# Seven products per block with partial sums that are copied between PSUM banks, in both matrix products of a feed-forward layer

## The diff under test

Both layers now compute their seven products with shared partial sums. The four results lie in banks A, B, C and D; product 1 opens A, and after it the bank is copied to B; products 6 and 7 go on top of B, which is copied to C after 6 and to D after 7; products 2, 3 and 4 are accumulated onto A, C and D. Product 5 (E) is apart and belongs to B and C. In the first layer VectorE makes the three copies, ScalarE copies E to SBUF (`esb`), VectorE adds it to B and C in PSUM, and the GELU reads PSUM. In the second ScalarE makes the copies, and VectorE adds five banks to the output tiles, E to two half rows at once. Sums of inputs fall from five to four in each set, each now built from the one before it. The hidden values of pair `P` + 2 are loaded once all seven products of `P` are done, where before four of them sufficed. The lines added, cut:

```diff
...
+    def fbank(R, which):
+        return {"A": 0, "C": 1, "D": 4, "E": 4, "B": 5}[which] + R % 2 * 2
...
+    def order7(P):
+        return (1, 2, 5, 6, 7, 3, 4) if P == 0 else (1, 5, 6, 2, 7, 3, 4)
...
+    def obank(P, which):
+        return (0, 1, 2, 3, 6, 7)[(5 * P + "AEBCD".index(which)) % 6]
...
+    def taken(P, which):
+        if P == 0:
+            return "AFEBCD".index(which) + 1
+        return 5 * P + 1 + "EABCD".index(which) + 1
...
+            bA, bB, bC, bD = (bank(fbank(R, x)) for x in "ABCD")
+            e = esb[:, R % 2 * 512:(R % 2 + 1) * 512]
+            v.wait_ge(pe_f, 7 * R + 1)
...
+            v.tensor_copy(bB, bA).then_inc(v_k, 1)
+            v.wait_ge(pe_f, 7 * R + 3)
+            v.tensor_copy(bC, bB).then_inc(v_k, 1)
+            v.wait_ge(pe_f, 7 * R + 5)
+            v.wait_ge(a_s, R + 1)
+            v.tensor_copy(bD, bB).then_inc(v_k, 1)
+            v.tensor_tensor(bB, bB, e, ALU.add).then_inc(v_c, 1)
+            v.wait_ge(pe_f, 7 * R + 6)
+            v.tensor_tensor(bC, bC, e, ALU.add).then_inc(v_c, 1)
...
+            for g in (1, 0):
+                first = fbank(R, "AD"[g])
+                if g == 1:
+                    a.wait_ge(pe_f, 7 * R + 7)
+                a.wait_ge(v_c, 2 * R + 2 - g)
+                for q in range(2):
...
+                    w = ps8[:, first:first + 2, q * 256:(q + 1) * 256].rearrange("p i (a c) -> p a i c", a=2)
...
+            a.wait_ge(pe_f, 7 * R + 2)
+            if R >= 2:
+                a.wait_ge(v_c, 2 * (R - 1))
+            a.activation(esb[:, R % 2 * 512:(R % 2 + 1) * 512], bank(fbank(R, "E")), AF.Copy).then_inc(a_s, 1)
...
+        def fork(P, name, src, dst, free):
+
+            a.wait_ge(pe_o, done(P, name))
+            if P > 0:
+                a.wait_ge(v_o, taken(P - 1, free))
+            else:
+                a.wait_ge(pe_p, 1)
+            a.activation(bank(obank(P, dst)), bank(obank(P, src)), AF.Copy).then_inc(a_k, 1)
...
+        load_h(2)
+        for P in range(2 * NG):
+            fork(P, 1, "A", "B", "E")
+            fork(P, 6, "B", "C", "B")
+            fork(P, 7, "B", "D", "C")
+            if 1 <= P and P + 2 < 2 * NG:
+                load_h(P + 2)
...
+        def pair(R, which, w, x, fresh=False):
+
+            u = R % 8
+            for q in range(2):
+                f = 2 * u + q
+                for j in range(4):
+                    k = t.matmul(bank(fbank(R, which))[:, q * 256:(q + 1) * 256], w[:, j, f * 128:(f + 1) * 128], x[:, j, :],
+                                 start=fresh and q == 0 and j == 0, stop=j == 3, skip_group_check=True)
+            k.then_inc(pe_f, 1)
...
+                for b in (1, 3, 7):
+                    k = t.matmul(bank(b), ident[:], w1s[:, 0:512], start=True, stop=True)
+                k.then_inc(pe_p1, 1)
...
             if R >= 2:
...
+                t.wait_ge(a_g, 4 * (R - 1))
+            pair(R, "A", w1q(0, 0), bq(i, 0, 0, xnt), True)
             if R == 0:
                 t.wait_ge(a_h, NFT)
+            pair(R, "E", w1sum(0), bsum(i, 0), True)
+            t.wait_ge(v_k, 3 * R + 1)
+            pair(R, "B", w1sum(1), bsum(i, 1))
+            pair(R, "A", w1q(0, 1), bq(i, 1, 0, xnt))
             if i == 1:
+                t.wait_ge(v_df, u + 1)
+            t.wait_ge(v_k, 3 * R + 2)
+            pair(R, "B", w1q(1, 0), bq(i, 0, 1, xnt16))
+            pair(R, "C", w1sum(2), bq(i, 1, 1, xnt))
+            t.wait_ge(v_k, 3 * R + 3)
+            pair(R, "D", w1q(1, 1), bsum(i, 2))
...
+        def product(P, name, a, b, va, vb, fs=range(16)):
+
+            which = {1: "A", 2: "A", 3: "C", 4: "D", 5: "E", 6: "B", 7: "B"}[name]
+            out = bank(SPARE if (P, name) == (0, 2) else obank(P, which))
+            fresh = name in (1, 5) or (P, name) == (0, 2)
...
+            elif name == 1:
+                if P == 1:
+                    t.wait_ge(v_o, taken(0, "F"))
+                elif P > 1:
+                    t.wait_ge(v_o, taken(P - 2, "D"))
+            elif name == 5:
+                if P > 0:
+                    t.wait_ge(v_o, taken(P - 1, "A"))
+            elif (P, name) == (0, 2):
+                t.wait_ge(a_g, 4 * NR)
+            elif name in (6, 2):
+                t.wait_ge(a_k, 3 * P + 1)
+            elif name in (7, 3):
+                t.wait_ge(a_k, 3 * P + 2)
             else:
+                t.wait_ge(a_k, 3 * P + 3)
             for f in fs:
+                k = t.matmul(out, a(f), b[:, f, :], start=fresh and f == 0, stop=f == 15 and P < 2, skip_group_check=True)
...
+            p1 = (h(0, 0), w2q(0, 0), xq(0, 0), wq4(0, 0))
+            p2 = (h(0, 1), w2q(1, 0), xq(0, 1), wq4(1, 0))
+            p3 = (hsum(2), w2q(1, 1), xsum(2), wq4(1, 1))
+            p4 = (h(1, 1), w2sum(2), xq(1, 1), wsum(2))
+            p5 = (hsum(0), w2sum(0), xsum(0), wsum(0))
+            p6 = (hsum(1), w2sum(1), xsum(1), wsum(1))
+            p7 = (h(1, 0), w2q(0, 1), xq(1, 0), wq4(0, 1))
...
+                product(P, 1, *p1, range(14))
+                t.wait_ge(a_g, 4 * NR)
+                for which in "BCD":
+                    k = t.matmul(bank(obank(0, which)), ident[:], w2q(1, 1)[:, 0, :], start=True, stop=True)
+                k.then_inc(pe_p, 1)
+                product(P, 1, *p1, range(14, 16))
+                product(P, 2, *p2)
+                t.wait_ge(v_hx, 4)
+                product(P, 5, *p5)
+                values(0)
+                product(P, 6, *p6)
+                values(1)
...
+                product(P, 1, *p1)
                 if P == 1:
                     values(2)
+                t.wait_ge(v_hx, 4 * P + 4)
+                product(P, 5, *p5)
+                if P == 1:
+                    values(3)
+                product(P, 6, *p6)
+                product(P, 2, *p2)
+            product(P, 7, *p7)
+            product(P, 3, *p3)
+            product(P, 4, *p4)
     blk = ctx.enter_context(nc.Block())
     blk.sync(sync_prog)
...
+            else:
+                if P == 1:
+                    attention(k0, taken(P - 1, "D"))
+                    v.wait_ge(v_v, k0 + 1)
+                take_both(P)
+                if P == 1:
+                    attention(k1, taken(P, "E"))
+                    v.wait_ge(v_v, k1 + 1)
+                    wv_sums(range(3, 4))
+                if more:
+                    hsums(P + 1, 0)
+                    hsums(P + 1, 1)
+                take(P, "A", k1, 0)
+                if more:
+                    hsums(P + 1, 2)
+                    hsums(P + 1, 3)
+                take(P, "B", k0, 1)
+                if more:
+                    xv(P + 1)
+                take(P, "C", k1, 1)
+                take(P, "D", k0, 0)
...
+            o = xo2[P % 2].rearrange("p (k c) -> p k c", k=2)[:, :, 512:1024]
+            v.tensor_tensor(o, o, bank(obank(P, "E")).unsqueeze(1).to_broadcast([128, 2, 512]), ALU.add).then_inc(v_o, 1)
```

More of the change, by code:

```diff
@@ L168, in bank @@
         return ps[:, b * 512:b * 512 + w]
+    ps8 = ps[:].rearrange("p (b c) -> p b c", b=8)
     def bank16(b):
@@ L205, in build_program @@
     pe_o = sem("pe_o")
[L206 to L209, removed]
+    pe_f = sem("pe_f")
+    pe_p1 = sem("pe_p1")
+    pe_p = sem("pe_p")
     a_own = sem("a_own")
@@ L223, in build_program @@
     a_g = sem("a_g")
+    a_k = sem("a_k")
     v_own = sem("v_own")
@@ L249, in build_program @@
     v_c = sem("v_c")
+    v_k = sem("v_k")
     p_add = sem("p_add")
@@ L412, in h2, with done @@
         return t.rearrange("p (k t i c) -> p k t i c", k=2, t=4, i=2)
-    def adds(m):
-        return 12 * (m // 7) + (2, 4, 5, 6, 8, 10, 12)[m % 7]
-    OBANK = (6, 0, 1, 2, 3, 7)
+    def order7(P):
+        return (1, 2, 5, 6, 7, 3, 4) if P == 0 else (1, 5, 6, 2, 7, 3, 4)
+    def done(P, name):
+        return 7 * P + order7(P).index(name) + 1
+    def obank(P, which):
+        return (0, 1, 2, 3, 6, 7)[(5 * P + "AEBCD".index(which)) % 6]
+    SPARE = 7
+    def taken(P, which):
+        if P == 0:
+            return "AFEBCD".index(which) + 1
+        return 5 * P + 1 + "EABCD".index(which) + 1
     def sync_prog(sp):
@@ L507, in sync_prog @@
         sp.wait_ge(d_xs, 16 * NG)
-        sp.wait_ge(pe_w, NR)
+        sp.wait_ge(pe_f, 7 * (NR - 1) + 3)
         load_xo(0)
         load_xo(1)
-        sp.wait_ge(pe_x, NR)
+        sp.wait_ge(pe_f, 7 * (NR - 1) + 6)
         load_xv(0)
@@ L587, in pool_prog @@
         gp.wait_ge(v_dot, NT)
-        gp.wait_ge(v_df, 16)
+        gp.wait_ge(v_df, 8)
         gp.wait_ge(v_fin, 2)
@@ L596, in pool_prog @@
             load_wv(j)
-        w2_sums = ((w2sum(1), w2q(1, 0), w2q(1, 1), ALU.add), (w2q(1, 0), w2q(1, 0), w2q(0, 0), ALU.subtract),
-                   (w2sum(2), w2q(0, 0), w2q(1, 1), ALU.add), (w2sum(0), w2q(0, 0), w2q(0, 1), ALU.add),
-                   (w2q(0, 1), w2q(0, 1), w2q(1, 1), ALU.subtract))
+        w2_sums = ((w2sum(0), w2q(0, 1), w2q(0, 0), ALU.subtract), (w2sum(1), w2q(1, 1), w2sum(0), ALU.subtract),
```

(203 more changed lines are left out.)

80 lines of the change are left out of this document (16 added, 64 removed).

## What the kernel has to compute

```python
def _L0_attn_ref(X, Wq, bq, Wk, bk, Wv, bv):
    Q = X @ Wq + bq
    K = X @ Wk + bk
    V = X @ Wv + bv
    dk = jnp.sqrt(jnp.asarray(D_OUT, dtype=X.dtype))
    S_ = jnp.einsum('bqd,bkd->bqk', Q, K)
    S_ = jnp.tril(S_) / dk
    A = jax.nn.softmax(S_, axis=2)
    out = jnp.einsum('bqk,bql->bql', A, V)
    return out
def _L0_ffn_ref(x, W1, b1, W2, b2):
    def _ternary(w):
        scale = jnp.maximum(jnp.mean(jnp.abs(w)), 1e-08)
        w_t = jnp.clip(jnp.round(w / scale), -1.0, 1.0)
        return w + jax.lax.stop_gradient(w_t - w)
    h = jnp.einsum('bsd,fd->bsf', x, _ternary(W1)) + b1
    h = jax.nn.gelu(h, approximate=False)
    out = jnp.einsum('bsf,df->bsd', h, _ternary(W2)) + b2
    return out

# x: 16 x 4096 x 1024 fp32; W1: 4096 x 1024; W2: 1024 x 4096
x = L0_attn_X
xn = _layernorm(x, axis=-1)
x = x + _L0_attn_ref(xn, Wq, bq, Wk, bk, Wv, bv) + _L0_ffn_ref(xn, W1, b1, W2, b2)
```

## The kernel as it stood

| | |
|---|---|
| time, median of 3 (lowest, highest) | 2544.1 us (2541.31, 2544.94) |
| span of the profiled execution | 2541.0 us |
| spans of the eight cores | 2532.3 to 2541.0 us |
| TensorE matmul busy | 2503.7 us, 99% of the span |
| VectorE, ScalarE, GpSimd busy | 1854.7, 941.1, 468.7 us |
| first layer's rounds | 120, from 824.1 to about 1558 us |
| TensorE busy, 2000 to 2500 us | 500.00 of 500.00 us |
| VectorE busy, 2000 to 2500 us | 367.03 us |
| mean granted TensorE clock by core | 0.998 to 1.000 |

### Profiler output for the unedited kernel

How to read it: one execution, slowest core, us unless ns; L and a number is a source line. 1 busy time by engine, 2 the same in 40 slices (tenths; PEclk the granted TensorE clock), 3 DMA queues, 4 the chain that set the end, 5 groups by cost and what they waited for, 6 DMA issues and landing times.

```text
span 2541.0 us, 42930 instructions; the slowest of 8 cores (2532.3 to 2541.0 us)
## 1 busy us (share of the span) xinstructions
PE 2503.7 (99%) x15506; PEld 1490.9 (59%) x15588; DVE 1854.7 (73%) x2700; ACT 941.1 (37%) x1717; POOL 468.7 (18%) x349
## 2 busy tenths in 40 slices
PE   7999999999999999999999999999999999999999
PEld 3545445544444888888888886444444444444444
DVE  4755776678678777777777777877777777777774
ACT  3676666554444666666666663000000000000000
POOL 0011120001220664421131110111111111111110
PEclk9999999999999999999999999999999999999999
DMA  9666874343333422322222233455454555455441
GB/s 265 199 197 199 240 202 151 127 133 123 114 119 119 142 101 113 121 101 100 117 111 107 100 109 104 148 151 157 157 169 159 161 162 162 159 163 173 154 160 63
DMA packets 104368, 369.27 MB, mean 145 GB/s; under 512 B 11440, under 2 KB 27840, under 8 KB 90592
## 3 DMA queue, kind: packets, MB, share of 16 engines
q1 hardware_dynamic: 64448, 227.99, 26.8%
q0 software_dynamic: 21280, 73.50, 10.3%
q10 hardware_dynamic: 18432, 65.02, 8.2%
HBM read 251.09 MB, written 117.47 MB: 145 GB/s over the span
## 4 chain that ended last, share of the span: by engine, by line
PE 95%; DMA 3%; DVE 1%; issue 1%; ACTq 0%; ACT 0%; SPq 0%; POOL 0%; DVEq 0%; POOLq 0%
PE ps L1267 29%; PE ps L1340 28%; PE ps L1161 18%; PE ps L1148 9%; PE ps L1348 7%; PE ps L1260 2%; DMA out<-w2s 1%; PE ps L1128 1%; PE ps L1170 1%; DMA w2s<-wkt 1%; PE ps L1321 1%; DMA w1s<-rrd 0%; ACTq L1013 0%; DVE w1s L900 0%; DVE w2s L853 0%
## 5 line engine op out<-in xcount | busy, mean ns | idle before, releaser
L1161 PE MATMUL ps<-xnt,r 128*128 128x512 bf16 (+3 forms) x2252 | 466.0, 361 | 2.3
L1267 PE MATMUL ps<-xnt,w1s 128*128 128x256 f16 x3840 | 458.4, 273 | 0.0
L1267 PEld LDWEIGHTS ps<-xnt,w1s 128*128 128x128 fp8e4 x3840 | 375.7, 98 | 43.5
L1267 PE MATMUL ps<-xnt,w2s 128*128 128x256 bf16 (+1 forms) x2880 | 353.6, 273 | 0.0
L1161 PEld LDWEIGHTS ps<-xnt,r 128*128 128x128 bf16 x2304 | 216.8, 98 | 222.0
L663 DVE TENSOR_REDUCE r<-ps 128x1 f32<-128x512 f32 (+3 forms) x288 | 183.5, 643 | 167.7 <-PE ps L1161 164.1
L1091 ACT ACTIVATE r<-r,b1l 128x512 f16<-128x512 f32 x472 | 301.1, 718 | 0.0
L1267 PEld LDWEIGHTS ps<-xnt,w2s 128*128 128x128 fp8e4 x2880 | 281.8, 98 | 32.8
L814 DVE TENSOR_TENSOR r<-ps,xnt 128x1024 f32<-128x1024 f32 x120 | 146.9, 1224 | 156.6 <-PE ps L1267 156.6
L985 ACT ACTIVATE ps<-ps,r 128x512 f32<-128x512 f32 (+3 forms) x288 | 179.9, 625 | 156.0 <-DVE r L663 155.3
L1148 PE MATMUL ps<-xnt,r 128*128 128x512 bf16 x1002 | 222.4, 379 | 2.7 <-ACT xnt L1008 1.5
(11 more groups left out here) (136 smaller groups left out, 3133.2 us busy)
## 6 DMA issues: line engine op xcount, KB each, us to landing
hs<-r SPq DMA_DIRECT2D x60, 1024.0 KB, 3.8
r<-x SPq DMA_DIRECT2D x93, 512.0 KB, 6.3
xnt<-xs SPq DMA_DIRECT2D x30, 1024.0 KB, 5.9
w1s<-hs ACTq DMA_DIRECT2D x60, 512.0 KB, 6.6
r<-hs ACTq DMA_DIRECT2D x60, 512.0 KB, 6.6
w2s<-x SPq DMA_DIRECT2D x35, 512.0 KB, 4.8
w2s<-w1t POOLq DMA_DIRECT2D x32, 512.0 KB, 8.3
xs<-xnt SPq DMA_DIRECT2D x16, 1024.0 KB, 4.9
```

Source lines behind the costliest of these rows:

```text
L1161: m = t.matmul(b, qt[:, o:o + 128], xnt[:, c * 4096 + j * 512:c * 4096 + j * 512 + w], start=j == 0, stop=j == NJ - 1)
L1267: k = t.matmul(bank(b)[:, h * 256:(h + 1) * 256], w[:, j, f * 128:(f + 1) * 128], x[:, j, :], start=j == 0, stop=j == 3)
```

## A guess before measuring

TensorE was taken to bound the kernel everywhere. 2544.1 us plus 90 us of first-layer stalls minus 4 us at the turn between the layers gave 2630 us, range 2596 to 2662 us; slower by over 0.2% had 0.93.

## Measured

The kernel now needs 4.0% more time.

The kernel takes 2645.0 us where it took 2544.5: 1.0399 times the time before, 95% interval 1.0384 to 1.0413. Ratios here rest on executions in which no die was disturbed; over these alone the medians are 2544.1 and 2645.0 us.

The account below looks back on a forecast made before the run.

Parts of the forecast that it names:

- removed work frees nothing: Both layers: VectorE's removed additions, four of 1.22 us a first-layer round, lay under the matmuls, so dropping them gains no time.
- ScalarE's copies in the second layer hide: Second layer: ScalarE's copies have a whole product of over 3 us to hide in.
- The price of a first-layer stall: First layer: each copy overruns its 0.87 us window, stalling 0.20 to 0.31 us; 360 stalls of about 0.25 us, 90 us.
- The rival, a plain copy in 0.4 us or less: First layer: all three copies fit, stalls vanish, 2541 us; no own chance, within 0.2% had 0.03, faster 0.04.
- The reductions at 643 ns: VectorE's reductions from PSUM, cited as agreeing that a copy with a PSUM operand gets no doubled rate.
- The turn between the layers: Between the layers: the 2.3 us wait for hidden sums should shrink, as last results skip two additions; 4 us back.
- The wait that was to stay: Turn between the layers: the 4.8 us wait was to stay unchanged.

## Looking back

### Why the prediction was right, and where its sum was off

The forecast was slower, 2630 us with a range of 2596 to 2662; the kernel took 2645.0.

**The main cause.** In each of the 120 rounds of the first layer TensorE waits three times for VectorE to copy a PSUM bank. One product of eight matmuls, 0.87 us, is all that lies between the end of the product that fills the bank and the start of the one that needs the copy made. Counted from the start of that hiding product, the copy starts after 0.34 us (0.27 for the middle one), lasts 0.70 us, and TensorE goes on 0.14 us after it: 1.18 us (1.11 for the middle one). The stalls are 0.31, 0.25 and 0.31 us, the round grows from 6.11 to 6.97 us, and 0.86 x 120 = 103 us is the loss; a core compared with itself lost 104.2 us in that stage. Three runs leave no other cause of that size. With every copy and product kept, but two products of the next round put between so that at least 1.75 us hides each copy, the kernel took 2541.1 us, 0.9997 times the kernel before. With half of each copy left out (0.43 us each, the products in their old order) it took 2551.6 us. With the first layer put back as it was and the second as changed it took 2542.8 us.

**That removed work frees nothing: right.** VectorE's four additions of 1.22 us a round and most of its half-width additions in the second layer went; with the copies and additions that came for them, its busy time is 282 us lower. They lay under TensorE, which had run through both stages almost without a gap. No run gave any of it back in the kernel's time: with both layers changed and the stalls hidden the kernel is 0.9997 times the kernel before, and with the second layer's part alone 1.0002 times. At most it has a share in the 2.5 us that the turn and the second layer gave (below), which is not shown.

**That ScalarE's copies in the second layer hide: right.** Each has 3.45 us or more of matmuls to hide in, against 0.58 us of copying. TensorE has no wait for them in the changed kernel.

**The price of a first-layer stall: right in kind, added up too low.** The forecast put a stall at 0.20 to 0.31 us, 0.25 in the middle, and 360 stalls at 90 us. Its own terms give more: 0.34 us to the start of the copy, 0.64 to 0.68 us of copying, 0.05 us for the signal and 0.11 us for the weight load, less the 0.87 us that hides them, are 0.27 to 0.31 us. The middle, 0.29 us, makes 104 us, which is what the first layer lost. So the low end of the stall was mis-added, and that is where the 14 us went. Against the measurement the terms miss a little, and it is luck that the misses cancel. The start, 0.34 us, held for the two copies behind two waits, but the middle one, behind one wait, started after 0.27. The copy was taken as 0.64 to 0.68 us, from VectorE's other operations on 512 elements from PSUM, but took 0.70. The way back, 0.05 and 0.11 us together, measured 0.14, with the weight load only 0.03 us ahead of its matmul (1205.48 and 1205.51); the forecast named no row for the 0.05.

**The rival, a plain copy in 0.4 us or less: it did not come true.** The copy took 0.70 us. The Trainium skill, page "VectorE: DVE Perf Modes", section "Why PSUM operands drop a tier", says that an fp32 operation with an operand in PSUM runs at the single rate. The trace agrees: 256 columns more cost 0.70 - 0.43 = 0.27 us, 1.05 ns a column, which is also the pace of the two-input additions (1.22 us for 1024 columns, 0.69 us for 512: 1.04 ns a column). The reductions at 643 ns, which the forecast called in agreement, were no test of this, as they are not copies; the copy of half the columns is.

**The turn between the layers: the right sign, with two steps wrong.** It was to give back 4 us, by a shorter wait for the sums of hidden values, while a wait of 4.8 us stayed. From the second layer's first matmul to the end the eight cores took 976.0 to 983.0 us before (978.3 in the mean) and 975.2 to 976.2 us after (975.8): 2.5 us less. The wait of 2.3 us for the sums of hidden values did go, on every core. But 0.2 to 1.2 us of a new wait, 0.65 us of three matmuls that set up PSUM banks for the copies, and a longer tail after the last matmul (5.3 us, 4.5 before), none of which the forecast had, took most of it. The wait that was to stay did not: before, TensorE waited for sums of inputs on six of the eight cores, 0.9 to 5.0 us on each, and after the change on one core, for 0.7 us. In the four other kernels that ran with the second layer as changed no core waited there for more than 0.2 us. Which part of the change shortened it is not shown, and of the kernel before there is one profiled execution.

### What to carry to other kernels

Before a value is sent from TensorE to another engine and back inside a stream that TensorE fills, add up the whole trip (here 0.17 us for the rest of the last matmul's record, 0.10 us to the other engine's start, or 0.16 where a second wait follows, 0.70 us for 512 fp32 columns, 0.14 us back) and put at least that much independent matmul work between; if one product is too short, take it from the next round into the other set of banks. A trip that overshoots by 0.25 to 0.31 us and is made 360 times costs 4%. Taking work off an engine that isn't the bound pays nothing against that, and a comparison of stages should be made on the same core, and over all cores: one core after against another before gave 6.8 us for a stage whose mean changed by 2.5.

### What was not expected of the hardware

- Two waits ahead of an instruction cost 0.07 us more than one, if the one that is fulfilled last comes first: swapping the order at two places took 17.4 us off the first layer (838.0 to 820.6 us), as 2 x 0.07 x 120 = 17 us says, and 17 to 18 us off the kernel (2645.0 to 2626.6 and 2627.9).
- VectorE copying and adding inside PSUM, and ScalarE's GELU reading there, while TensorE writes other banks, costs the matmuls nothing that can be seen: sixteen matmuls of 256 columns take 1.91 us with or without it, and with the stalls hidden the first layer took 734.3 us, 733.8 before.
- The GELU of 512 elements takes 688 ns read from PSUM, against 718 ns read from SBUF before.
